# Context parts kept in DRAM after one split, and the softmax scale on GpSimd, in a two-layer cross-attention and expert kernel

## The diff under test

The first attention pass splits the context with ScalarE (high part) and VectorE (low part), in four chunks, one in each of the slots 2 to 5 of a batch, and stores both parts to a DRAM tensor. The two later passes load both parts from there, twice the bytes of the raw context, and split nothing. GpSimd no longer splits; it scales the probabilities, one instruction for each head, which VectorE did before.

```diff
-def attention_pass(nc, tag, ident, first_tile, HP, ctx_t, wk_t, ...):
+def attention_pass(nc, tag, ident, first_tile, HP, ctx_t, ctx_parts, split_here, wk_t, ...):
...
+                if split_here and 2 <= k < 2 + DC and (not isinstance(b, int) or b + 2 < NB):
+                    yield ("split", b + 2, par, k - 2)
...
+                def kept(b, n):
+                    return ctx_parts[bass.ds(b, 1), n].rearrange("o p c k -> p (o c) k")
+
+                def keep_parts(b, par):
+                    sp.wait_ge(ctx_split, (b + 1) * DC)
+                    sp.dma_start(kept(b, 0), f32(c_hi[:, par])).then_inc(ctx_kept[par], 16)
+                    sp.dma_start(kept(b, 1), f32(c_lo[:, par])).then_inc(ctx_kept[par], 16)
+
+                def load_parts(b, par):
+                    sp.dma_start(f32(c_hi[:, par]), kept(b, 0)).then_inc(ctx_here[par], 16)
+                    sp.dma_start(f32(c_lo[:, par]), kept(b, 1)).then_inc(ctx_here[par], 16)
...
                 def program(b, par, last, half_b):
-                    if not isinstance(b, int) or b + 2 < NB:
-                        sp.wait_ge(ctx_split, b + 2)
+                    more = not isinstance(b, int) or b + 2 < NB
+                    if more and split_here:
+                        sp.wait_ge(ctx_split, (b + 2) * DC)
                         load_ctx(b + 2)
...
                     for s in slots(b, par, last):
+                        if s[0] == "scores" and s[1] == 2 and more and not split_here:
+                            sp.wait_ge(unit_done, slot_count(b, K(3, 1, 0)))
+                            load_parts(b + 2, par)
+                        if s[0] == "split" and s[3] == DC - 1:
+                            keep_parts(s[1], par)
...
             @block.gpsimd
             def _(pool):
-                def split_ctx(b, par):
-                    wait_first(pool, ctx_in, b * 16 + 16, passed)
-                    nc.gpsimd.tensor_copy(c_hi[:, par], c_raw[:]).then_inc(ctx_hi_done, 1)
-                    pool.wait_ge(ctx_hi_done, b + 1)
-                    nc.gpsimd.tensor_tensor(c_lo[:, par], c_raw[:], f32(c_hi[:, par]), ALU.subtract).then_inc(ctx_split, 1)
...
+                def program(b, par, last, half_b):
+                    for k in range(NH):
+                        wait_first(pool, inv_done, head(b, k) + 1, passed)
+                        nc.gpsimd.tensor_scalar(probs[:, k % 2, 0:NK], probs[:, k % 2, 0:NK], row_inv[:, k % 2:k % 2 + 1],
+                                                None, ALU.mult).then_inc(p_done, 1)
+
+                batches(pool, program)
...
             # scalar
+                        elif s[0] == "split":
+                            _, cb, cp, c = s
+                            if c == 0:
+                                act.wait_ge(ctx_in, (cb + 1) * 16)
+                                act.wait_ge(unit_done, slot_count(b, K(3, 1, 0)))
+                                act.wait_ge(ctx_kept[cp], (half_b + 1) * 32)
+                            nc.scalar.activation(c_hi[:, cp, c], c_raw[:, c], ACT.Copy).then_inc(ctx_hi_done, 1)
...
             # vector
                     nc.vector.reciprocal(row_inv[:, k % 2:k % 2 + 1], row_sum[:, k % 2:k % 2 + 1]).then_inc(inv_done, 1)
-                    dve.wait_ge(inv_done, g + 1)
-                    nc.vector.tensor_scalar(probs[:, k % 2, 0:NK], probs[:, k % 2, 0:NK], row_inv[:, k % 2:k % 2 + 1],
-                                            None, ALU.mult).then_inc(p_done, 1)
...
+                        elif s[0] == "split":
+                            _, cb, cp, c = s
+                            dve.wait_ge(ctx_hi_done, cb * DC + c + 1)
+                            nc.vector.tensor_tensor(c_lo[:, cp, c], c_raw[:, c], f32(c_hi[:, cp, c]), ALU.subtract).then_inc(ctx_split, 1)
...
+        parts = scratch("ctx_parts", (NB, 2, P, DC, NKP))
```

More of the change, by code:

```diff
@@ L312, in assign_banks, with attention_pass @@
     return next(found for apart in (2, 0) if (found := search(0, [[]] * banks, apart)))
-def attention_pass(nc, tag, ident, first_tile, HP, ctx_t, wk_t, wv_t, bk_cols, bv_cols, queries, attended):
+def attention_pass(nc, tag, ident, first_tile, HP, ctx_t, ctx_parts, split_here, wk_t, wv_t, bk_cols, bv_cols, queries, attended):
     HD = P // HP
@@ L365, in attention_pass @@
         wk_hi, wk_lo, wv_hi, wv_lo = (st.sb(n, [P, DC, TW], F32R) for n in ("wk_hi", "wk_lo", "wv_hi", "wv_lo"))
-        c_raw = st.sb("c_raw", [P, DC, NKP], F32)
+        c_raw = st.sb("c_raw", [P, DC, NKP], F32) if split_here else None
         c_hi = st.sb("c_hi", [P, 2, DC, NKP], F32R)
@@ L399, in attention_pass @@
         ctx_in, ctx_hi_done, ctx_split = st.sem("ctx_in"), st.sem("ctx_hi_done"), st.sem("ctx_split")
+        ctx_kept = [st.sem(f"ctx_kept{i}") for i in range(2)]
+        ctx_here = [st.sem(f"ctx_here{i}") for i in range(2)]
         unit_done, unit_hi, unit_lo = st.sem("unit_done"), st.sem("unit_hi"), st.sem("unit_lo")
@@ L499, in _ @@
                 sp.dma_start(w_raw, wk_t.rearrange("(c p) n -> p c n", p=P)).then_inc(w_in, 16)
-                load_ctx(0)
+                if split_here:
+                    load_ctx(0)
+                else:
+                    load_parts(0, 0)
                 sp.dma_start(bk[:], bk_cols).then_inc(b_in, 16)
@@ L508, in _ @@
                     load_q(0, t)
-                sp.wait_ge(ctx_split, 1)
-                load_ctx(1)
+                if split_here:
+                    sp.wait_ge(ctx_split, DC)
+                    load_ctx(1)
+                    keep_parts(0, 0)
+                else:
+                    load_parts(1, 1)
                 for u in order:
@@ L515, in program @@
                 def program(b, par, last, half_b):
-                    if not isinstance(b, int) or b + 2 < NB:
-                        sp.wait_ge(ctx_split, b + 2)
+                    more = not isinstance(b, int) or b + 2 < NB
+                    if more and split_here:
+                        sp.wait_ge(ctx_split, (b + 2) * DC)
                         load_ctx(b + 2)
+                    if split_here and isinstance(b, int) and b == 0:
+                        keep_parts(1, 1)
                     for s in slots(b, par, last):
+                        if s[0] == "scores" and s[1] == 2 and more and not split_here:
[3 more added lines that the diff above has]
+                            keep_parts(s[1], par)
                         if s[0] == "scores" and s[1] % HP == HP - 1 and not last:
@@ L533, in _ @@
                     sp.wait_ge(o_stored[par], 16 * NB // 2)
+                    if split_here:
+                        sp.wait_ge(ctx_kept[par], 32 * NB // 2)
             @block.gpsimd
             def _(pool):
-                def split_ctx(b, par):
-                    wait_first(pool, ctx_in, b * 16 + 16, passed)
-                    nc.gpsimd.tensor_copy(c_hi[:, par], c_raw[:]).then_inc(ctx_hi_done, 1)
-                    pool.wait_ge(ctx_hi_done, b + 1)
-                    nc.gpsimd.tensor_tensor(c_lo[:, par], c_raw[:], f32(c_hi[:, par]), ALU.subtract).then_inc(ctx_split, 1)
[L544 to L550, removed]
+                if split_here:
+                    wait_first(pool, ctx_in, 32, passed)
+                    for c in range(DC):
+                        nc.gpsimd.tensor_copy(c_hi[:, 1, c], c_raw[:, c]).then_inc(ctx_hi_done, 1)
+                        pool.wait_ge(ctx_hi_done, DC + c + 1)
+                        nc.gpsimd.tensor_tensor(c_lo[:, 1, c], c_raw[:, c], f32(c_hi[:, 1, c]), ALU.subtract).then_inc(ctx_split, 1)
+                def program(b, par, last, half_b):
[4 more added lines that the diff above has]
+                batches(pool, program)
             @block.tensor
@@ L578, in _ @@
                 pe.wait_ge(w_lo_done, 1)
-                pe.wait_ge(ctx_split, 1)
+                if split_here:
+                    pe.wait_ge(ctx_split, DC)
+                else:
+                    pe.wait_ge(ctx_here[0], 32)
                 seen_v = False
@@ L621, in program @@
                             if u[0] == "v" and u[1] == 0 or u == K(0, 0, 1):
-                                pe.wait_ge(ctx_split, b + 2)
+                                if split_here:
+                                    pe.wait_ge(ctx_split, (b + 2) * DC)
+                                else:
+                                    pe.wait_ge(ctx_here[1 - par], (half_b + par + 1) * 32)
                             unit(b, u, bank_free(b, u) if begin == 0 else None, begin, end)
@@ L652, in _ @@
                 nc.scalar.activation(wk_hi[:], w_raw, ACT.Copy).then_inc(w_hi_done, 1)
-                act.wait_ge(ctx_in, 16)
-                nc.scalar.activation(c_hi[:, 0], c_raw[:], ACT.Copy).then_inc(ctx_hi_done, 1)
+                if split_here:
+                    act.wait_ge(ctx_in, 16)
+                    for c in range(DC):
+                        nc.scalar.activation(c_hi[:, 0, c], c_raw[:, c], ACT.Copy).then_inc(ctx_hi_done, 1)
```

(12 more changed lines are left out.)

## The computation

```python
x = x + L0_xattn(layernorm(x), ctx)          # ctx: (16, 722, 512), the same in both layers
x = x + L0_ffn(layernorm(x))                 # 8 experts, each takes its top 400 tokens
x = x + L1_xattn(layernorm(x), ctx)
x = x + L1_ffn(layernorm(x))                 # 8 experts, at most 200 tokens each
# xattn:
k, v = ctx @ Wk + bk, ctx @ Wv + bv          # head width 64 in layer 0, 32 in layer 1
out = softmax(q k^T * scale) v @ Wo + bo
```

## The kernel as it stood

| what | value |
|---|---|
| time, median of 3 runs | 4701.96 us (4695.62 to 4707.2) |
| profiled execution: span | 4702.0 us |
| TensorE matmul (PE) | 85% busy, 3992.0 us |
| VectorE (DVE) | 59%, 2758.2 us |
| ScalarE (ACT) | 38%, 1801.1 us |
| GpSimd (POOL) | 17%, 816.7 us |
| mean granted TensorE clock | 0.913 of full speed |
| DMA | hardware queue 26.3% of 16 engines' span |

### One profiled run, no edit

One profiled execution on the slowest core, in us unless ns is written; L12 is line 12 of the kernel. 1 busy time (PEld: TensorE's weight loads), 2 busy tenths in 40 slices (PEclk: granted clock), 3 DMA queues, 4 the chain that ended last, 5 costly groups with the idle time before them and its releaser, 6 DMA issues. The chain is left out here.

```text
span 4702.0 us, 63279 instructions
## 1 busy us (share of the span) xinstructions
PE 3992.0 (85%) x21562; PEld 3536.0 (75%) x21562; DVE 2758.2 (59%) x4646; ACT 1801.1 (38%) x3199; POOL 816.7 (17%) x303
## 2 busy tenths in 40 slices
PE   5799999997999999864799999479999898998557
PEld 5688888886888888843678787468888787887345
DVE  4466666654666656536454555457777777776454
ACT  2344444443444444411223332134444444444122
POOL 0111111101112111020243342011010101000125
PEclk9899999998999999976799999689999999998768
DMA  3422222213322222132343342232121212110344
GB/s 117 126 71 72 81 73 70 68 41 91 74 78 75 68 69 71 36 100 71 124 121 123 116 128 81 77 105 61 45 59 47 58 45 57 47 48 20 82 142 124
DMA packets 276323, 371.87 MB, mean 79 GB/s; under 512 B 48132, under 2 KB 180356, under 8 KB 276172
## 3 DMA queue, kind: packets, MB, share of 16 engines
q1 hardware_dynamic: 263116, 349.89, 26.3%
q0 software_dynamic: 13056, 19.86, 2.4%
HBM read 244.39 MB, written 54.18 MB: 63 GB/s over the span
## 5 line engine op out<-in xcount | busy, mean ns | idle before, releaser
L690 ACT ACTIVATE a_pt<-a_tp 121x600 fp32r<-121x600 f32 x512 | 344.2, 672 | 982.9 <-PE a_tp L616 982.9
L616 PE MATMUL a_tp<-ident,a_work 100*121 100x100 f32 x3072 | 436.9, 280 | 202.8 <-DVE a_work L744 192.5
L616 PEld LDWEIGHTS a_tp<-ident,a_work 100*121 100x121 f32 x3072 | 408.2, 194 | 242.9 <-DVE a_work L744 227.9
L539 POOL CAST a_c_hi<-a_c_raw 128x2904 fp32r<-128x2904 f32 x45 | 117.5, 2612 | 2562.1 <-PE a_up L68 1697.4
L68 PE MATMUL a_up<-a_c_hi,a_wk_lo 128*128 128x362 f32 (+1 forms) x1536 | 549.7, 358 | 0.0
L68 PE MATMUL a_up<-a_wv_hi,a_c_lo 128*121 128x512 f32 x1152 | 482.9, 419 | 73.8 <-DVE a_wv_lo L712 73.8
L68 PE MATMUL a_up<-a_c_lo,a_wk_hi 128*128 128x362 f32 (+1 forms) x1536 | 528.0, 344 | 0.0
L68 PE MATMUL a_up<-a_c_hi,a_wk_hi 128*128 128x362 f32 (+1 forms) x1536 | 527.2, 343 | 0.0
L744 DVE TENSOR_SCALAR a_work<-a_work,a_row_inv 100x722 f32<-100x722 f32 x512 | 503.9, 984 | 17.9
L666 ACT ACTIVATE a_kx<-a_up,a_bk 128x362 fp32r<-128x362 f32 (+1 forms) x768 | 389.3, 560 | 213.1 <-PE a_up L68 213.1
L764 DVE TENSOR_TENSOR a_pt<-a_tp,a_pt 121x600 fp32r<-121x600 f32 x512 | 400.0, 781 | 118.6 <-ACT a_pt L690 103.4
(11 more groups left out here) (255 smaller groups left out, 7554.8 us busy)
## 6 DMA issues: line engine op xcount, KB each, us to landing
f_w_raw<-in_L_w SPq DMA_DIRECT2D x80, 1024.0 KB
a_c_raw<-in_ctx_t SPq DMA_DIRECT2D x48, 1452.0 KB, 6.4
a_q_in<-queries SPq DMA_DIRECT2D x512, 50.0 KB, 2.2
a_kx<-a_k_low SPq DMA_DIRECT2D x256, 90.5 KB, 2.1
a_kx<-a_k_low SPq DMA_DIRECT2D x256, 90.0 KB, 2.1
queries<-q_q_out SPq DMA_DIRECT2D x48, 400.0 KB, 2.7
a_q_in<-queries SPq DMA_DIRECT2D x512, 25.0 KB, 1.8
a_kx<-a_k_low SPq DMA_DIRECT2D x256, 45.2 KB, 1.9
```

What stands on the lines that cost most here:

```text
L616: mm = nc.tensor.transpose(tp[0:KR, j // 3, (j % 3) * NQ:(j % 3 + 1) * NQ], probs[:, s[2] % 2, j * KR:(j + 1) * KR], ident[0:NQ, 0:NQ])
L690: nc.scalar.activation(pt_hi[:, :, s[2] % HP, :].rearrange("p (a j) q -> p a j q", a=2), tp[0:KR, :, 0:3 * NQ].rearrange("p a (j q) -> p a ...
```

## A guess before measuring

TensorE was taken to bound the attention passes, stopped there by waits for the scaling of the probabilities. The sum was 4702 - 192 (waits) - 45 (slow clock) - 8 (pass starts) + 60 (GpSimd scaling) = about 4517 us, range 4430 to 4610.

## Measured

Slower: a run takes 3.0% more time than it did.

The kernel became slower: 4842.5 us (median of 4, 4837.87 to 4844.38) against 4704.6 us, a ratio of 1.030 (95% interval 1.029 to 1.032). The profiled execution has a span of 4842.2 us.

The account below looks back on a forecast made before the run.

Parts of the forecast that it names:

- What stops TensorE before the change: Attention passes: TensorE's transposes wait 192.5 us for VectorE's probability scaling, held up while GpSimd's long split instructions run.
- What the new split gains: Attention passes without GpSimd's long split instructions: 192 us of waits, 45 us of slow clock and 8 us at pass starts.
- 192 of stalls: Attention passes: nearly all of the 192.5 us that TensorE's transposes waited for the scaling goes.
- 45 of slow clock: TensorE after each of the 45 stalls: about 1 us of slow clock goes too, 45 us, estimated from the transposes.
- 8 at the starts of passes: The later attention passes start without a split, which gives some 8 us by estimate.
- loading and storing the parts fits into gaps: Attention passes: the context parts loaded and stored, and the chunks of the split, fit into gaps; no cost counted.
- the price of the scaling on GpSimd: Layer 1, about 192 of 256 heads: 0.2 to 0.6 us more a head, 40 to 115 us, likeliest 60.
- The length: GpSimd's scaling of 722 columns: 1.1 us judged by its cast, 1.6 us by its subtraction.
- The slack: Layer 1: scaling ends 0.2 us before its transposes; VectorE gains 0.1 to 0.2 us; both taken off the added time.
- over 3 us to spare: Layer 0's attention passes: over 3 us of room for the longer GpSimd scaling, so no cost counted there.
- The strongest way to a slower kernel: GpSimd scaling of 2.5 us costs 1.7 us in 192 heads, 326 against 192 saved: about 4835 us; chance of slower 0.07.

## Afterwards

### Why the prediction was wrong

The forecast was faster, about 4517 us of 4702 us; the kernel measured 4842.5 us, 3.0% slower. The main cause: the scaling of the probabilities on GpSimd takes 2.10 us where VectorE takes 0.60 us, and 192 heads of layer 1 had next to no slack for it and 64 of layer 0 too little. With the scaling put back on VectorE and all else left as changed, the kernel took 4456.2 us; the scaling's move alone costs 386.3 us.

- What stops TensorE before the change: right. The forecast read VectorE's long scalings, up to 6.7 us, as held up while GpSimd subtracts for the split. With that subtraction cut into two and four instructions, the longest scaling fell from 6.73 to 3.70 and 1.81 us, beside GpSimd pieces of 6.43, 3.48 and 1.86 us, and the kernel took 4517.0 and 4453.9 us. The subtraction beside the 6.63 us scaling of before, which started at 3750.51 us and ended at 3757.14 us, 0.40 us after it:

```profile
3750.42 6.32 POOL L541 TENSOR_TENSOR a_c_lo<-a_c_raw,a_c_hi 128x2904 fp32r<-128x2904 f32 x1
```

  Each of the 49 scalings that took over 0.7 us before ended 0.39 to 0.40 us after a GpSimd instruction: 42 after a subtraction and 7, of up to 3.03 us, after GpSimd's cast, which the forecast did not name. The Trainium skill, page "SBUF — State Buffer", section "Who interferes with whom", says of VectorE's scalar operations in a two-port mode and of GpSimd that whoever issues first gets a shared port pair for the whole instruction; the trace agrees, in that the hold-up goes by the length of one GpSimd instruction and not by GpSimd's busy time. Not shown by any run here is that the scaling runs in such a mode, nor who issued first: in 8 of the 49 cases the scaling's recorded start is the earlier one, by 11 to 36 ns, and it still ended after GpSimd's instruction.

- What the new split gains: right in the sum, in part by luck, 245 us forecast (192 of stalls, 45 of slow clock, 8 at the starts of passes) and 246 us measured with the scaling on VectorE. Its terms were off: TensorE's wait fell by 159.5 us (192.5 to 33.0), and the busy time of its matmuls by 99 us (3992.0 to 3892.9), as the mean granted clock rose from 0.913 to 0.929 of full speed. The clock gave back about twice the estimate: TensorE was busy at 1.2 GHz, the lower of its two levels, for 442 us before and for 252 us with the scaling on VectorE, and half of the difference is 95 us. The two errors, 32 us too much for the stalls and some 50 us too little for the clock, partly cancel.

- That loading and storing the parts fits into gaps: no cost of it shows. With the parts kept in DRAM and the scaling on VectorE the kernel took 4456.2 us, and with GpSimd's split in four pieces and nothing kept, 4453.9 us. With every pass splitting for itself on ScalarE and VectorE it was 15 to 17 us slower than with the parts loaded.

- The step that failed is the price of the scaling on GpSimd, forecast at 40 to 115 us, likeliest 60. It measured 386 us, 302 in layer 1 and 85 in layer 0 (with the scaling on VectorE in layer 1 alone the kernel took 4540.9 us). Three parts of that step were wrong.

  The length: 1.1 to 1.6 us was read off GpSimd's cast and its subtraction; this form takes 2.10 us. Neither row was of the same operation.

  The slack: the forecast took off 0.2 us of slack and 0.1 to 0.2 us that VectorE would gain. There was next to neither. The 0.2 us came from one head: before the change the scaling ended 0.05, 0.17 and 0.23 us before the transposes in the three short slots of a group of four heads (medians of 64; a slot is the stretch of a batch's list for one head), and 0.05 us lies there even where TensorE waits for the scaling. The forecast took the scaling as the end of a chain; what sets the pace in layer 1 is a loop from transposes to transposes, through the copy on ScalarE, the exponential behind it, the reciprocal and the scaling. With the scaling on VectorE one turn took 3.48 us (3618.99 to 3622.47 us), and TensorE did not idle before the second transposes, so its own work in such a slot is about as long as the loop:

```profile
3618.99 0.88 PE L645 MATMUL a_tp<-ident,a_work 100*121 100x100 f32 x6
...
3622.47 0.82 PE L645 MATMUL a_tp<-ident,a_work 100*121 100x100 f32 x6
```

  With 2.10 us on GpSimd a turn took 4.98 us, of which TensorE idled 1.34 us. VectorE's maximum is not in the loop, so what VectorE gained did not count. With the exponential ahead of the copy the period fell to 4.00 us, though the kernel still took 4747.3 us, since the slot after each product with the values stalled as before.

  Layer 0: "over 3 us to spare" holds in six of its eight slots. The two in which TensorE has one unit of the value projection and no product with the values are short: with VectorE doing it, the scaling ends 0.82 and 0.64 us before the transposes there (medians). A scaling 1.5 us longer made nearly all of the 85 us in 64 such heads.

- How much each part weighs: with a GpSimd product of two tensors, 1.39 us, inside the 1.1 to 1.6 us forecast, the kernel took 4648.1 us, so the price would have been 192 us and not 60 even with the right length. The missed slack and layer 0 are 132 us of the 326 us by which the price was missed (192 - 60), the length the other 194 us (386 - 192).

- In that price, waiting is not all. In layer 1's pass the waits for the scaling rose by 218 us (17.9 to 236.3) against the kernel with the scaling on VectorE, and the same 6382 matmuls took 86 us longer (1120.3 to 1206.6), at a mean granted clock of 0.92 in place of 0.96. Together they are 304 us, about the 302 us of layer 1. Of the 86 us some 61 are the clock, by an estimate: TensorE was busy at 1.2 GHz, half speed, for 179 us of that pass in place of 56 us. The rest is not the clock, and what it is was not tested: with GpSimd scaling only half the columns the clock stayed at 0.96, and the matmuls still took 33 us longer (1120.3 to 1153.3). The layer 1 rows of these kernels (stretch, its length, busy us and count of PE, PEld, DVE, ACT and POOL, then granted clock, DMA share and GB/s), first with the scaling on VectorE, then on GpSimd, then on GpSimd with half the columns:

```profile
2920.00:4112.00 1192.00, 1120.32 (x6382) 1014.09 (x6382) 834.37 (x1505) 567.44 (x1123) 0.00 (x0) 0.96 0.26 76
```

```profile
3003.00:4497.00 1494.00, 1206.60 (x6382) 1049.17 (x6382) 695.64 (x1248) 563.87 (x1123) 537.28 (x256) 0.92 0.20 61
```

```profile
2937.00:4259.00 1322.00, 1153.31 (x6382) 1008.16 (x6382) 692.17 (x1248) 563.80 (x1122) 305.45 (x256) 0.96 0.23 69
```

- The strongest way to a slower kernel that the forecast named, a GpSimd scaling of 2.5 us that ends at 4835 us, is what happened in kind: 2.10 us, 4842.5 us. That its time came within 8 us is luck. It left out the 45 and 8 us that the forecast counted as gained; with them its own sum is about 4783 us (4702 - 245 + 326), and at 2.10 us, with the same slack and the same 192 heads, about 4707 us (1.3 us x 192 = 250). It was given too small a chance, 7 in 100, since the only evidence on the length was two other operations.

### What to carry to other kernels

Before moving an instruction to another engine, find a row of that very operation on that engine, and count the slots in which its turn of the loop, through every queue it passes, is as long as the bottleneck's own work: there the extra time is paid in full (in layer 1, 1.58 us a head for a scaling 1.50 us longer). Where VectorE is held up by a long GpSimd instruction, cutting that instruction into four did as much here (4453.9 us) as moving its work to two other engines and DRAM (4456.2 us), with an edit of a few lines. A change of two parts is best costed, and run, as two.

### What the runs showed that was not expected

- GpSimd's multiplication of 100x722 by one value for each row takes 2.10 us, by a constant 2.02 us, but as a product of two tensors, one of them read with step zero, 1.39 us. With 361 columns the first form takes 1.19 us, so about 2.5 ns a column and 0.3 us at the start.
- The mean granted clock of layer 1's pass did not follow the sum of its waits for the scaling. It was 0.96 with 17.9 us of waits (scaling on VectorE), 0.92 with 236.3 us (the change), 0.93 with 81.9 us (31 waits of up to 5.8 us, before the change), but 0.97 with 147.2 us (186 waits, 0.8 us on average, GpSimd's product of two tensors). Whether the length of a single wait decides it, these runs do not show. The rows of the last two, before the change and with the product of two tensors:

```profile
3072.00:4360.00 1288.00, 1154.49 (x6382) 1037.87 (x6382) 914.23 (x1505) 570.16 (x1124) 136.23 (x30) 0.93 0.20 52
```

```profile
2952.00:4295.00 1343.00, 1143.81 (x6378) 998.65 (x6379) 692.15 (x1248) 563.20 (x1122) 355.86 (x256) 0.97 0.23 68
```
